# Mixing values with probabilities in quarters of TensorE's array, in two parts, with every engine's order planned anew

### Which function is being tuned?

```python
def local_attention(q, k, v):
    b, h, n, d = q.shape
    w = WINDOW
    nw = n // w
    ...
    bk2, bv2 = (look(bk), look(bv))
    ...
    sim = jnp.einsum('bhwie,bhwje->bhwij', bq, bk2) * QK_SCALE
    sim = jnp.where(mask, -jnp.finfo(sim.dtype).max, sim)
    attn = jax.nn.softmax(sim, -1)
    out = jnp.einsum('bhwij,bhwje->bhwie', attn, bv2)
    return out.reshape(b, h, n, d)

for i in range(DEPTH):
    x = attn_layer(shift_tokens(x), Wqkv[i], q_scale[i], k_scale[i], Wo[i]) + x
    x = ffn_layer(shift_tokens(x), ln_g[i], ln_b[i], W1[i], b1[i], W2[i], b2[i]) + x
```

### What was edited?

`mix` becomes two functions. A matmul of before takes 128 keys (rows) and 64 features (columns); one of after takes 64 keys and 64 features, a quarter of the array. In the first part (phase 0) the lower 64 keys write one bank and the upper 64 keys the other; in the second part (phase 1, `mix_rest`) they exchange the banks and add to what is there. Two semaphores are new: TensorE waits for the end of its own first part before the second. The lines of `band` and its transfers are as before. The orders in the `fused_step` of TensorE, ScalarE, GpSimd and VectorE are all changed; TensorE's is shown whole, of the others the beginnings (ScalarE's, GpSimd's, VectorE's, in this order).

```diff
...
+            def mix_half(odd, j, phase):
+
+
+                for i in range(MIX_PAIRS // 2):
+                    for tile in range(TILES):
+                        for half in range(2):
+                            bank = half ^ phase
+                            keys = slice(half * HALF_ROWS, (half + 1) * HALF_ROWS)
+                            first = tile * TILE_WINDOWS + half * 2
+                            end = min(first + 3, TILES * TILE_WINDOWS)
+                            pair = j * MIX_PAIRS + bank * (MIX_PAIRS // 2) + i
+                            for side in range(2):
+                                rows = slice(side * HEAD_DIM, (side + 1) * HEAD_DIM)
+                                at = (side * PAIRS + pair) * WINDOW
+                                feats = slice((2 * pair + side) * HEAD_DIM, (2 * pair + side + 1) * HEAD_DIM)
+                                last = mm(wide_half[bank][rows, i * TOKENS + first * WINDOW:i * TOKENS + end * WINDOW],
+                                          v_sb[odd][keys, tile, feats],
+                                          band[keys, first + tile:end + tile, at:at + WINDOW],
+                                          start=phase == 0 and i == 0 and tile == 0, stop=phase == 1,
+                                          skip_group_check=True)
+                return last
+
             def mix(layer, seq, odd, place, j):
 
 
...
                     pe.wait_ge(lowered, nth(n + 1, TILES, j))
                 else:
                     pe.wait_ge(att_ready, nth(n, MIXES, j - 1))
-                cut = (TILE_WINDOWS + 1) * WINDOW
-                for i in range(MIX_PAIRS):
-                    pair = j * MIX_PAIRS + i
-                    for side in range(2):
-                        rows = slice(side * HEAD_DIM, (side + 1) * HEAD_DIM)
-                        at = (side * PAIRS + pair) * WINDOW
-                        feats = slice((2 * pair + side) * HEAD_DIM, (2 * pair + side + 1) * HEAD_DIM)
-                        mm(wide[rows, i * TOKENS:i * TOKENS + cut], v_sb[odd][:, 0, feats],
-                           band[:, 0:TILE_WINDOWS + 1, at:at + WINDOW], start=True, stop=False, skip_group_check=True)
-                        last = mm(wide[rows, i * TOKENS + P:(i + 1) * TOKENS], v_sb[odd][:, 1, feats],
-                                  band[:, TILE_WINDOWS + 1:, at:at + WINDOW], start=False, stop=True,
-                                  skip_group_check=True)
-                last.then_inc(mixed, 1)
+                pe.sem_inc(mix_seen, 1)
+                mix_half(odd, j, 0).then_inc(half_mixed, 1)
+
+            def mix_rest(layer, seq, odd, place, j):
+
+                n = layer * SEQS + seq
+                pe.wait_ge(half_mixed, nth(n, MIXES, j))
+                pe.sem_inc(mix_seen, 1)
+                mix_half(odd, j, 1).then_inc(mixed, 1)
 
             def unify(layer, seq, odd, place, pair, begins):
 
...
                 if spots[2]:
                     unify(*of(spots[2], 1), spots[2][1], starts(spots[2]))
                 if spots[1]:
+                    scores(*of(spots[1], 1), 0)
                     turn_unit(*of(spots[1], 1), 2, 0)
-                    scores(*of(spots[1], 1), 0)
-                    turn_unit(*of(spots[1], 1), 2, 1)
-                if spots[0]:
-                    project(*of(spots[0], 0), spots[0][1], starts(spots[0]), 2)
                 if spots[2]:
                     ff_turn_x(*spots[2])
                 if spots[1]:
+                    turn_unit(*of(spots[1], 1), 2, 1)
+                if spots[0]:
+                    project(*of(spots[0], 0), spots[0][1], starts(spots[0]), 2)
+                if spots[1]:
                     turn_unit(*of(spots[1], 1), 3, 0)
                     mix(*of(spots[1], 0), 0)
+                    mix_rest(*of(spots[1], 0), 0)
                     turn_unit(*of(spots[1], 1), 3, 1)
                 if spots[0]:
                     project(*of(spots[0], 0), spots[0][1], starts(spots[0]), 3)
...
                     ff_turn_normed(*spots[2])
                 if spots[1]:
                     mix(*of(spots[1], 0), 1)
+                    mix_rest(*of(spots[1], 0), 1)
                 if spots[0]:
                     turn_unit(*of(spots[0], 0), 1, 0)
                     project_v(*of(spots[0], 0), starts(spots[0]), 1)
                 if spots[2]:
                     ff_up_of(*spots[2], 0)
+                if spots[1]:
+                    unify(*of(spots[1], 0), spots[1][1], starts(spots[1]))
+                if spots[2]:
+                    ff_up_of(*spots[2], 1)
                 if spots[0]:
                     turn_unit(*of(spots[0], 0), 1, 1)
                 if spots[2]:
-                    ff_up_of(*spots[2], 1)
                     ff_up_of(*spots[2], 2)
                 if spots[0]:
                     scores(*of(spots[0], 0), 0)
+                    project(*of(spots[0], 1), spots[0][1], starts(spots[0]), 0)
                     turn_unit(*of(spots[0], 0), 2, 0)
-                    project(*of(spots[0], 1), spots[0][1], starts(spots[0]), 0)
+                    project(*of(spots[0], 1), spots[0][1], starts(spots[0]), 1)
                     turn_unit(*of(spots[0], 0), 2, 1)
-                    project(*of(spots[0], 1), spots[0][1], starts(spots[0]), 1)
                     turn_unit(*of(spots[0], 0), 3, 0)
-                if spots[1]:
-                    unify(*of(spots[1], 0), spots[1][1], starts(spots[1]))
-                if spots[0]:
                     project(*of(spots[0], 1), spots[0][1], starts(spots[0]), 2)
+                if spots[1]:
+                    mix(*of(spots[1], 1), 0)
+                    mix_rest(*of(spots[1], 1), 0)
+                if spots[0]:
                     turn_unit(*of(spots[0], 0), 3, 1)
-                if spots[1]:
-                    mix(*of(spots[1], 1), 0)
-                if spots[0]:
-                    project(*of(spots[0], 1), spots[0][1], starts(spots[0]), 3)
-                    scores(*of(spots[0], 0), 1)
                 if spots[2]:
                     ff_down_of(*spots[2])
                 if spots[0]:
+                    scores(*of(spots[0], 0), 1)
+                    project(*of(spots[0], 1), spots[0][1], starts(spots[0]), 3)
+                    project_v(*of(spots[0], 1), starts(spots[0]), 0)
+                if spots[1]:
+                    mix(*of(spots[1], 1), 1)
+                if spots[0]:
                     turn_unit(*of(spots[0], 1), 0, 0)
                 if spots[1]:
-                    mix(*of(spots[1], 1), 1)
-                if spots[0]:
-                    project_v(*of(spots[0], 1), starts(spots[0]), 0)
+                    mix_rest(*of(spots[1], 1), 1)
+                if spots[0]:
                     turn_unit(*of(spots[0], 1), 0, 1)
                     project_v(*of(spots[0], 1), starts(spots[0]), 1)
 
...
                 if spots[1]:
+                    exponentials(*of(spots[1], 0), 1)
+                    take_unit(*of(spots[1], 1), 0, 0)
                     take_v(*of(spots[1], 1), 0)
                     take_unit(*of(spots[1], 1), 0, 1)
+                if spots[2]:
+                    take_out(*of(spots[2], 1), 1)
...
                 if spots[0]:
+                    bound_squares(*of(spots[0], 0), 0)
                     rotate(*of(spots[0], 0), 0)
-                    bound_squares(*of(spots[0], 0), 0)
-                if spots[1]:
-                    scale_unit(*of(spots[1], 1), 3)
...
+                if spots[0]:
+                    sum_squares(*of(spots[0], 0), 0)
                 if spots[0] and starts(spots[0]):
                     make_table(*spots[0])
                 if spots[0]:
+                    sines(*of(spots[0], 0), 0)
                     cosines(*of(spots[0], 0), 0)
-                    sines(*of(spots[0], 0), 0)
-                    sum_squares(*of(spots[0], 0), 0)
-                    sines(*of(spots[0], 0), 1)
                     sum_squares(*of(spots[0], 0), 1)
...
```

More of the change, by code:

```diff
@@ L236, in build @@
         probs_ready, probs_turned = sem("probs_ready"), sem("probs_turned")
+        half_mixed, mix_seen = sem("half_mixed"), sem("mix_seen")
         band_ready = [sem(f"band_ready{t}") for t in range(TILES)]
@@ L835, in fused_step @@
                 if spots[1]:
+                    scores(*of(spots[1], 1), 0)
                     turn_unit(*of(spots[1], 1), 2, 0)
-                    scores(*of(spots[1], 1), 0)
+                if spots[2]:
+                    ff_turn_x(*spots[2])
+                if spots[1]:
                     turn_unit(*of(spots[1], 1), 2, 1)
@@ L892, in fused_step @@
                 if spots[0]:
-                    project_v(*of(spots[0], 1), starts(spots[0]), 0)
+                    turn_unit(*of(spots[0], 1), 0, 0)
+                if spots[1]:
+                    mix_rest(*of(spots[1], 1), 1)
+                if spots[0]:
                     turn_unit(*of(spots[0], 1), 0, 1)
@@ L1208, in fused_step @@
```

(91 more changed lines are left out.)

14 lines of the change are left out of this document (1 added, 13 removed).

### Where does the old version spend its time?

How to read it: one execution, slowest core, us unless ns; L and a number is a source line. 1 busy time by engine, 2 the same in 40 slices (tenths; PEclk the granted TensorE clock), 3 DMA queues, 4 the chain that set the end, 5 groups by cost and what they waited for, 6 DMA issues and landing times.

```text
span 3529.7 us, 111650 instructions
## 1 busy us (share of the span) xinstructions
PE 3262.3 (92%) x42916; PEld 2098.7 (59%) x42916; DVE 2974.2 (84%) x3179; ACT 2088.4 (59%) x3321; POOL 2444.9 (69%) x2590
## 2 busy tenths in 40 slices
PE   5899589999999999999999999999999999999984
PEld 3555356666666665666665666666656666666653
DVE  5777579898898988888888888888888988889875
ACT  3666356666565665656666666665656656666652
POOL 0000378887887877877887878877878878788861
PEclk9999789999999999999999999999999999999997
DMA  2000011111211111111111111112111111111111
GB/s 67 2 0 0 1 32 27 34 33 36 51 40 35 33 33 52 34 42 35 33 32 46 45 39 34 31 26 55 46 34 32 28 48 48 41 32 26 33 36 35
DMA packets 92818, 120.93 MB, mean 34 GB/s; under 512 B 24896, under 2 KB 43072, under 8 KB 92480
## 3 DMA queue, kind: packets, MB, share of 16 engines
q1 hardware_dynamic: 81680, 102.45, 11.6%
q10 hardware_dynamic: 10800, 13.87, 1.4%
HBM read 19.75 MB, written 2.10 MB: 6 GB/s over the span
## 4 chain that ended last, share of the span: by engine, by line
PE 55%; DVE 16%; issue 10%; ACT 4%; POOL 1%; SPq 1%; DMA 1%; DVEq 0%; ACTq 0%; POOLq 0%
PE quad L671 16%; PE rest L764 8%; PE rest L706 6%; PE rest L721 6%; PE quad L684 4%; PE rest L744 4%; PE rest L819 4%; DVE area_d L1736 3%; PE quad L805 3%; DVE area_d L1720 3%; PE rest L746 3%; DVE sumsq L1711 2%; DVE row_max L1743 2%; ACT L1252 1%; PE rest L699 1%
## 5 line engine op out<-in xcount | busy, mean ns | idle before, releaser
L1395 POOL TENSOR_TENSOR area_d<-area_d 128x1024 f32<-128x1024 f32 x384 | 908.6, 2366 | 132.0 <-DVE area_d L1720 118.5
L1404 POOL TENSOR_TENSOR area_d<-area_d,rnorm 128x1024 f32<-128x1024 f32 x384 | 746.0, 1943 | 31.1
L671 PE MATMUL quad<-w_qkv_sb,shifted 128*128 128x512 f32 x1536 | 736.6, 602 | 19.1 <-ACT v_odd L1106 9.0
L721 PEld LDWEIGHTS rest<-ident_f,area_d 128*128 128x128 f32 x3072 | 361.0, 141 | 291.2 <-issue 215.2
L1070 ACT ACTIVATE squares<-quad 128x1024 f32<-128x1024 f32 x384 | 393.3, 1024 | 232.8 <-PE quad L671 232.8
L1720 DVE TENSOR_TENSOR area_d<-quad,table 128x1024 f32<-128x1024 f32 x384 | 467.3, 1217 | 50.9 <-ACT squares L1070 39.8
L1736 DVE TENSOR_TENSOR area_d<-quad,table 128x1024 f32<-128x1024 f32 x384 | 467.1, 1216 | 48.9 <-ACT squares L1070 46.4
L721 PE MATMUL rest<-ident_f,area_d 128*128 128x128 f32 x3072 | 478.9, 278 | 20.5 <-POOL area_d L1404 9.8
L1711 DVE TENSOR_REDUCE sumsq<-squares 128x16 f32<-128x1024 f32 x384 | 460.1, 1208 | 11.1 <-issue 11.1
L1099 ACT ACTIVATE area_c<-rest 128x512 f32<-128x512 f32 x384 | 226.8, 591 | 345.1 <-PE rest L721 344.8
L671 PEld LDWEIGHTS quad<-w_qkv_sb,shifted 128*128 128x128 f32 x1536 | 271.5, 192 | 245.8 <-issue 217.0
(11 more groups left out here) (150 smaller groups left out, 5276.4 us busy)
## 6 DMA issues: line engine op xcount, KB each, us to landing
band<-area_c SPq DMA_DIRECT2D x1440, 64.0 KB
w_qkv_sb<-in_w_qkv ACTq DMA_DIRECT2D x15, 512.0 KB, 4.2
w_o_sb<-in_w_o ACTq DMA_DIRECT2D x5, 512.0 KB, 4.8
resid<-in_x SPq DMA_DIRECT2D x4, 512.0 KB, 5.9
result<-resid SPq DMA_DIRECT2D x4, 512.0 KB, 3.2
w_sb<-in_w ACTq DMA_DIRECT2D x5, 341.0 KB, 3.7
w_qkv_sb<-in_w_qkv SPq DMA_DIRECT2D x3, 512.0 KB, 6.5
w_sb<-in_w ACTq DMA_DIRECT2D x5, 192.0 KB, 2.5
```

What stands on the lines that cost most here:

```text
L671: last = mm(unit_ps[u % 2][:, i * CHUNK:(i + 1) * CHUNK], shifted[odd][:, tile * P:(tile + 1) * P], w_qkv_sb[:, at:at + CHUNK], start=True ...
L721: last = mm(turn_ps[:, i * P:(i + 1) * P], rotated[:, u, at:at + P], ident_f[:, :], start=True, stop=True, is_transpose=True)
L1395: tt(rotated[:, u, :], rotated[:, u, :], by_sin[:, u % 2, :], ALU.add).then_inc(rotation_done, 1)
L1404: tt(unit, unit, rnorm[:, tile, side, :].unsqueeze(2).broadcast_to([P, HEADS, HEAD_DIM]), ALU.mult)\
```

### How long did it take before?

| | before |
|---|---|
| time, median of 3 (us) | 3528.06 |
| lowest to highest (us) | 3526.36 to 3529.74 |
| profiled execution, its own time (us) | 3531.57 |
| its span (us) | 3529.7 |
| mean granted TensorE clock | 0.983 |
| TensorE matmul busy (us, share) | 3262.3, 92% |
| VectorE busy | 2974.2, 84% |
| GpSimd busy | 2444.9, 69% |
| ScalarE busy | 2088.4, 59% |

### What was expected?

TensorE was taken to set the pace until VectorE binds. About 390 us freed, less some 30 us of waits, let VectorE bind, so 30 us x 6 = 180 us come off: 3,345 us, between 3,255 and 3,450.

### Faster or slower?

The kernel now needs 0.69% less time.

The kernel with the change takes 3504.99 us (3500.13 to 3506.95), against 3528.9 us before in the same comparison: a ratio of 0.9931, 95% interval 0.9913 to 0.9948. That is 24 us or 0.7% faster. The forecast was 3,345 us, between 3,255 and 3,450.

The account below looks back on a forecast made before the run.

Parts of the forecast that it names:

- 712 us of TensorE: Fused stage: the old mixing's four groups add up to 711.7 us of TensorE for 6,144 instructions.
- 116 ns for an instruction: Old mixing on TensorE: each of 6,144 instructions costs 116 ns, since it hardly overlaps the next.
- 96 for all: New mixing on TensorE: all 12,288 instructions take 96 columns on quarters of the array.
- the score products (12.2 ns, weights of half the columns) times two: New mixing on TensorE: priced from the score products at about 25 to 27 ns each, some 320 us for 12,288.
- the forecast said 390: Fused stage: the new mixing frees about 390 us of TensorE, before some 30 us for new waits.
- Its rival, quarters that do not run side by side at 77 ns each: New mixing takes 950 us, TensorE grows by 235 us, kernel about 3,765 us; chance of slower 0.08.
- some 30 us for the waits between the parts: New mixing on TensorE: new waits between its two parts take some 30 us from the 390 us freed.
- time taken from TensorE comes off the end until VectorE binds: Fused stage: TensorE sets the pace, 482.4 of 500 us busy; falling to about 420, below VectorE's 439.
- VectorE at 93 to 94%: Fused stage: VectorE then binds, 93 to 94% busy instead of 88%; 30 us x 6 = 180 us come off.

### Why was the prediction wrong?

**The main cause: the old mixing was sized at 712 us of TensorE, and was 432 us.** The forecast added the busy times of four groups of matmuls (191.5 + 189.3 + 166.4 + 164.5), took 116 ns for an instruction, and concluded that they hardly overlap. The groups run through each other, so the sum counts the same time twice: all 6,144 mixing instructions together are busy for 432.0 us, 70 ns each. A run with the old mixing issued twice had 374 us more of TensorE busy, 61 ns an instruction, and took 345 us longer. A matmul over the whole array takes 216 ns for 256 columns in the same trace; at that rate the mixing's mean of 144 columns would take 121 ns one at a time and 61 ns two at a time. So the old form, of 128 keys and 64 features, ran two at a time already: one matmul leaves half the array's columns free, and one for the other head runs beside it. The sum of the groups came close to the price of one at a time by accident. The Trainium skill says it in "TensorEngine Tiling (Array Packing)", section "Key Properties": different tiles can load weights and multiply in parallel; its section "Available Configurations" has 128x64 as a form of two tiles. The traces agree, by the 61 ns.

Four quarters at a time instead of two halves, with twice as many instructions, gain nothing by that alone. What was left to gain is the width: a matmul of 64 keys leaves out windows in which its keys are not seen, and takes 96 columns or, in a quarter of them, 64 (the forecast had 96 for all), 88 in the mean instead of 144. At the same rate, and without the ends of the parts, that is 228 us instead of 373 us, an estimate of 145 us to gain; without the exchange of the banks the mixing did go from 432.0 to 283.0 us, 149 us less.

**The new mixing was sized rightly, by luck.** The forecast took the score products (12.2 ns, weights of half the columns) times two, 25 to 27 ns; measured are 339.5 us for 12,288 instructions, 27.6 ns. But the columns of the weight do not set that price. With the same weight of 64 columns an instruction cost 23.0 ns without the exchange of the banks and 34.9 ns in a run of one part alone with 128 columns. The mixing thus fell by 92.5 us, where the forecast said 390. Its rival, quarters that do not run side by side at 77 ns each, did not come about.

**The second part's price was in the forecast, nearly.** It had some 30 us for the waits between the parts; they are 26.8 us in the kernel after. Each part also ends with matmuls that run out with nothing beside them, which is within the 339.5 us. With the new mixing in the old orders, a run in which each half of the keys kept its bank, so that no wait was needed, had 93 us less of mixing and waiting on TensorE and was 28 us faster. The exchange of the banks thus takes back over half of the 149 us that the narrower matmuls save.

**The second step that failed: "time taken from TensorE comes off the end until VectorE binds".** With the right size the forecast's own sum would have been 432 - 320 - 30 = 82 us freed, too little for VectorE to bind, so all of it off and about 3,446 us; measured are 3504.99. The new mixing in the old orders took 79.5 us from TensorE's busy time and nothing from the kernel's (ratio 1.0018): TensorE waited 35.6 us between the parts, 41.4 instead of 14.7 us inside the score products, and 66.5 instead of 50.9 us for VectorE. In the new orders, a further 118 us of TensorE taken away (one part of the mixing alone) took 71 us off, about 0.6 us a us, with VectorE at 446.5 of 500 us. TensorE is busiest and still shares the pace with crossing waits: before the change it has 55% of the chain that ended last, not all of it. "VectorE at 93 to 94%" was never reached: TensorE went from 482.4 to 475.6 us in 500 and VectorE from 439.3 to 437.5.

**The orders were taken as given, and they are half the story.** The new orders with the old mixing were 22 us slower than before (1.0067). Only together do orders and mixing gain 0.7%: the new orders take VectorE out of the chain (16% to 3%, with the old mixing too) and pay with waits for ScalarE's copies, 72.3 us with the old mixing and 47.0 us with the new. Those 47 us are not to be had by moving two turns: a run that brought them to 8.2 us was no faster (3511.78 us), since 74 us of waits for VectorE appeared.

**What stays open.** Why the old orders pass nothing on is settled in part. The exchange of the banks accounts for 28 us of it; without the exchange TensorE was 105 us less busy than before the change, and the kernel still only 22 us faster (0.9938). Shorter sums on VectorE do not bring the gain back: with 253 us less work for it, old and new mixing came out alike (0.9947 and 0.9950); the rest of VectorE's work was not tried. Nor was GpSimd, which rises from 1% of the chain before to 7% in the run without the exchange. The longer stops inside the score products were not taken away alone, and a run with a turn between the parts (1.0127) came out slower for reasons that were not separated.

### What carries over to other kernels?

Busy times of groups on a pipelined engine are unions and may not be added: before sizing what a change removes, ask for the union of all the instructions that it replaces, or read one pass of them in order of time, from the first start to the start of what follows. Count how many tiles already run side by side in the old form, by the time per column of a full-width matmul: a form of half the array that already runs two at a time fills it, and only fewer columns are left to gain. A dependency between two parts on the same engine costs its wait and one more running out of the pipeline, here 0.49 us on a mix of 1.38 us. And a price found by adding work need not be paid back when work is taken away: here 374 us more of TensorE cost 345 us, while 79.5 us less, in the same orders, gave nothing.

### What did the runs show of the hardware?

Small float32 matmuls run side by side at the rate of full-width ones. A full-width matmul takes 216 ns for 256 columns. Tiles of 128x64 with 144 columns in the mean took 61 ns each, half of the 121 ns that this rate gives.

TensorE stops inside the score products for up to about 2 us at a time with no releaser in the profile (nothing that the profile shows as waited for). These stops come to 14.7 us (12 times) before, 28.1 (21) after, 41.4 (38) with the new mixing in the old orders, 38.3 (43) with the old mixing issued twice, and 1.4 (3) with the old mixing in the new orders. The first and the last have 42,916 matmuls and the others 49,060. The number alone does not set them: with two turns moved, the kernel after had 13.7 us (11), and with one part of mixing alone, at 42,916 matmuls, 12.4 us (11).

The kept traces tell what the stops wait for. TensorE's instructions come in packets of 16 KB on an instruction queue of the DMA, 225 packets (3.69 MB) before and 280 (4.59 MB) after. In all eleven traces together 232 such stops of over 0.3 us were found, and every one ends 1.2 to 1.6 us after the end of a packet on that queue, a range in which only 3 to 5% of the stage's time lies. So the stops are waits for instructions, by this coincidence; no run changed the supply alone. The Trainium skill, in "Runtime: NRT & Kernel Launch", section "Instruction fetch mechanics", calls the cost of crossing a block of 16 KiB mostly hidden. The traces agree with "mostly": 21 stops for 280 packets after, 38 for 280 with the new mixing in the old orders.

VectorE's load can fall a lot with little effect: 253 us less of its work, at 88% busy in the stage, brought 19 us.
